# Order of the neighbour rankings and of the constant setup on VectorE in a fused graph-layer and attention kernel

## The edit

The setup step of VectorE, which ran right behind the ranking of tile 0, becomes a stage of its own at the planned time 52. Before, a ranking was planned every 10.6 us until it ran 16 tiles ahead of the fetches. Now tiles 0 to 2 are ranked 10.6 us apart, tiles 2 to 11 are 16 us apart, and the rest are spaced evenly (34.3 us) until the last is planned 39.3 us ahead of its planned fetches. The steps within a ranking are 1.15, 1.6 or 3.2 us apart. The loads of adjacency tiles follow their rankings. The other edits make the code general for other block shapes: with these shapes they emit the same operations, but the wait for the residual copies now uses a semaphore for each block.

```diff
     RANK = 2 * ROUNDS + 2
     AGG = 5
-    rank_time = [max(8 + 10.6 * g, gathered(g - IDX + 1) + 8) for g in range(TILES)]
+
+    AHEAD, PACE = 11, 16.0
+    rank_time = [8 + 10.6 * min(g, 2) + PACE * max(0, min(g, AHEAD) - 2) for g in range(TILES)]
+    for g in range(AHEAD + 1, TILES):
+        rank_time[g] = rank_time[AHEAD] + (gathered(TILES - 3) - 8 - rank_time[AHEAD]) * (g - AHEAD) / (TILES - 1 - AHEAD)
+    at(52, "setup", 0)
     for g in range(TILES):
-        step = 1.15 if rank_time[g] == 8 + 10.6 * g else 3.2
+        step = 1.15 if g < 3 else 1.6 if g < AHEAD else 3.2
         at(max(0.0, rank_time[g - 2] + 1.3) if g >= 2 else 0.1 * g, "adj_load", g)
         for s in range(RANK):
             at(rank_time[g] + step * s, "rank", g, s)
...
             for kind, k, *more in ORDER:
-                if kind == "pre_stat":
+                if kind == "setup":
+                    setup()
+                elif kind == "pre_stat":
...
                         dve.tensor_scalar(floor[:, k % IDX:k % IDX + 1], top[:, k % IDX, TOP:TOP + 1], 0.0, NEG,
                                           ALU.is_gt, ALU.mult).then_inc(floor_dve, 1)
-                        if k == 0:
-                            setup()
```

More of the change, by code:

```diff
@@ L31, in build @@
     SPLIT = [[(0, 4), (4, 8)] for b in range(B)]
+    HALVES = [(0, 4), (4, 8)]
     BLOCKS = [(b, lo, hi) for b in range(B) for lo, hi in SPLIT[b]]
     NB = len(BLOCKS)
+    first_block = {b: min(f for f in range(NB) if BLOCKS[f][0] == b) for b in range(B)}
+    last_block = {b: max(f for f in range(NB) if BLOCKS[f][0] == b) for b in range(B)}
     LAG = 2
-    JOBS = [(0, n) for n in range(NH)]
+    JOBS = [(f, n) for f in range(len(SPLIT[0]) - 1) for n in range(NH)]
     for b in range(B):
         for n in range(NH):
-            JOBS.append((2 * b + 1, n))
+            JOBS.append((last_block[b], n))
             if n < LAG and b > 0:
-                JOBS.append((2 * b, NH - LAG + n))
+                JOBS.append((first_block[b], NH - LAG + n))
             elif n >= LAG and b + 1 < B:
-                JOBS.append((2 * b + 2, n - LAG))
+                JOBS.append((first_block[b + 1], n - LAG))
     NJ = len(JOBS)
     JOB = {block_head: j for j, block_head in enumerate(JOBS)}
-    first_block = {b: 2 * b for b in range(B)}
-    last_block = {b: 2 * b + 1 for b in range(B)}
     width = lambda f: P * (BLOCKS[f][2] - BLOCKS[f][1])
@@ L175, in build @@
     RES_BLOCKS = [f for f in range(NB) if BLOCKS[f][0] < NH]
-    for r, (lo, hi) in enumerate(SPLIT[0]):
-        last = max(ready[f] for f in RES_BLOCKS if BLOCKS[f][1] == lo)
+    for r, (lo, hi) in enumerate(HALVES):
+        last = max(ready[f] for f in RES_BLOCKS if lo <= BLOCKS[f][1] < hi)
         at(last + 5, "res", r)
@@ L320, in build @@
         sx_stored = [sem(f"sx_stored{i}") for i in range(2)]
-        res_in = [sem(f"res_in{i}") for i in range(len(SPLIT[0]))]
+        res_in = [sem(f"res_in{i}") for i in RES_BLOCKS]
         v_pe, v_act = sem("v_pe"), sem("v_act")
@@ L346, in build @@
         gate_at = lambda f, k: len(GATE) * f + GATE.index(k) + 1
+        row_at = [0]
+        for f, n in JOBS:
+            row_at.append(row_at[-1] + 16 * (1 if width(f) == 512 else NE))
         RANKED = 2 * ROUNDS
@@ L432, in _ @@
                         sp.dma_start(resid[q, lo * P:hi * P], sx[k % 2][q, 0:w])\
-                          .then_inc(res_in[k - first_block[b]], 16)
+                          .then_inc(res_in[k], 16)
                 elif kind == "q_store":
@@ L460, in _ @@
                     sp.wait_ge(row_act, k + 1)
-                    sp.dma_start(q_st[k % 3][96:97, :, 0:nt * P].bitcast(F32)
-                                 .rearrange("a e (t c) -> a (e t) c", c=P),
-                                 mrow[0:NE * nt, :].bitcast(F32)).then_inc(row_in, 16)
+                    if nt == 4:
+                        sp.dma_start(q_st[k % 3][96:97, :, :].bitcast(F32).rearrange("a e (t c) -> a (e t) c", c=P),
+                                     mrow[:, :].bitcast(F32)).then_inc(row_in, 16)
+                    else:
+                        for e in range(NE):
+                            sp.dma_start(q_st[k % 3][96:97, e, 0:nt * P].bitcast(F32)
+                                         .rearrange("a (t c) -> a t c", c=P),
+                                         mrow[4 * e:4 * e + nt, :].bitcast(F32)).then_inc(row_in, 16)
                 elif kind == "rep_load":
@@ L612, in _ @@
                         if b < NH:
-                            act.wait_ge(res_in[k - 2 - first_block[b]], 16 * (b + 1))
+                            act.wait_ge(res_in[k - 2], 16)
                     act.activation(sx[k % 2][:, 0:w], ps[:, 0:w], ACT.Identity, bias=b_hl[:, :]).then_inc(sx_act, 1)
@@ L630, in _ @@
                 elif kind == "row_c":
-                    m = NE * width(JOBS[k][0]) // P
                     act.wait_ge(row_pe, k + 1)
-                    wait(act, row_in, 16 * k)
-                    act.activation(mrow[0:m, :], gbank("row_t", k)[0:m, 0:P], ACT.Copy)\
+                    wait(act, row_in, row_at[k])
+                    act.activation(mrow[:, :], gbank("row_t", k)[0:NE * 4, 0:P], ACT.Copy)\
                        .then_inc(row_act, 1)
@@ L675, in _ @@
                 elif kind == "res_c":
-                    lo, hi = SPLIT[0][k]
+                    lo, hi = HALVES[k]
                     act.wait_ge(res_pe, k + 1)
@@ L829, in _ @@
                 elif kind == "row_t":
-                    m = NE * width(JOBS[k][0]) // P
                     ps = opened("row_t", k)
                     pe.wait_ge(mx_dve, max_from[k + 1])
-                    pe.transpose(ps[0:m, 0:P], mx[k % 2][:, :, 0:m // NE].bitcast(F32), ident[:, :])\
+                    pe.transpose(ps[0:NE * 4, 0:P], mx[k % 2][:, :, :].bitcast(F32), ident[:, :])\
                       .then_inc(row_pe, 1)
@@ L840, in _ @@
                     if k == unit_from[group_from[j]]:
-                        pe.wait_ge(row_in, 16 * (j + 1))
+                        pe.wait_ge(row_in, row_at[j + 1])
                     ps = opened("score", k)
@@ L897, in _ @@
                 elif kind == "res":
-                    lo, hi = SPLIT[0][k]
+                    lo, hi = HALVES[k]
                     ps = opened(kind, k)
-                    pe.wait_ge(res_in[k], 16 * NH)
+                    for f in RES_BLOCKS:
+                        if lo <= BLOCKS[f][1] < hi:
+                            pe.wait_ge(res_in[f], 16)
                     mm(ps[:, 0:(hi - lo) * P], centre[:, :], resid[:, lo * P:hi * P], start=True, stop=True)\
@@ L1120, in _ @@
                     dve.wait_ge(tail_in, 32 * (k + 1))
-                    for r, (r_lo, r_hi) in enumerate(SPLIT[0]):
+                    for r, (r_lo, r_hi) in enumerate(HALVES):
                         if r_lo < hi and lo < r_hi:
```

## The program it belongs to

```python
def _L0_gnn_ref(A, X, W, b):
    mask = A != 0
    pri = -jnp.arange(N, dtype=jnp.float32)
    scores = jnp.where(mask, pri, neg_inf)
    vals, idx = jax.lax.top_k(scores, 25)
    feats = jax.vmap(lambda x, i: x[i])(X, idx)
    feats = jnp.where((vals > neg_inf)[..., None], feats, neg_inf)
    agg = feats.max(axis=2)
    agg = jnp.where((mask.sum(-1) <= 25)[..., None], jnp.maximum(agg, 0.0), agg)
    return relu(einsum('bnf,fo->bno', concatenate([X, agg], -1), W) + b)
...
x = x + _L0_gnn_ref(adj, _layernorm(x), W, b)
x = x + _L0_ffn_ref(_layernorm(x), ...)
# in _L0_ffn_ref: 4 heads, 4 experts each
scores = einsum('bnesd,bntd->bnest', q, k) * d ** 0.5 + causal
qkv = einsum('bnest,bntd->bnesd', softmax(scores), v)
# then a softmax gate over the experts, two layer norms, a 2-layer MLP, a gate over the heads
```

## Where the time went without the edit

| what | value |
|---|---|
| profiled execution | 2728.33 us, span 2726.5 us |
| busy PE / DVE / ACT / POOL | 73% / 69% / 62% / 59% of the span |
| mean granted TensorE clock | 0.859 of full speed |
| first indirect fetch starts | 19.55 us |
| from one indirect fetch to the next, undisturbed | 1.25 us, of which 0.94 busy |
| VectorE's setup step | starts at 41.91 us after 23.40 us idle, until the last weight load landed |
| last index row of the rankings (tile 63) | 1910.8 us |
| last indirect fetch starts | 2379.8 us |
| GpSimd idle before fetches: for agg / table store / index | 183.2 / 98.4 / 4.2 us |

### One profiled run, no edit

How to read it: one execution, slowest core, us unless ns; L and a number is a source line. 1 busy time by engine, 2 the same in 40 slices (tenths; PEclk the granted TensorE clock), 3 DMA queues, 4 the chain that set the end, 5 groups by cost and what they waited for, 6 DMA issues and landing times.

```text
span 2726.5 us, 33920 instructions
## 1 busy us (share of the span) xinstructions
PE 2003.3 (73%) x10858; PEld 1022.5 (38%) x10858; DVE 1873.8 (69%) x2739; ACT 1680.6 (62%) x3928; POOL 1616.6 (59%) x1632
## 2 busy tenths in 40 slices
PE   0013857776788787878887788887888788878985
PEld 0002423333444444334443434443444444444432
DVE  6998868775878687867777677867656465645442
ACT  0003636664777667766686666766777577867873
POOL 6675577777776776666564766655776676700000
PEclk9999757986888878988898888987899788988987
DMA  4446564666666646565644656645566456622210
GB/s 94 90 101 147 123 134 103 131 118 133 132 133 134 127 112 141 119 142 127 126 103 105 141 125 127 131 102 109 110 128 132 90 113 126 120 72 65 67 33 19
DMA packets 203208, 305.80 MB, mean 112 GB/s; under 512 B 44596, under 2 KB 103416, under 8 KB 203032
## 3 DMA queue, kind: packets, MB, share of 16 engines
q0 software_dynamic: 51200, 104.96, 26.6%
q1 hardware_dynamic: 151832, 198.68, 25.9%
HBM read 239.48 MB, written 62.95 MB: 111 GB/s over the span
## 4 chain that ended last, share of the span: by engine, by line
PE 41%; DVE 26%; ACT 14%; issue 9%; DMA 6%; SPq 3%; ACTq 0%; DVEq 0%; POOL 0%; POOLq 0%
PE PVO L861 8%; PE MX L818 7%; DVE mx L1053 7%; ACT MX L652 7%; PE G L845 6%; DVE top L999 4%; DVE score L1001 4%; PE PVO L758 4%; ACT probs L641 3%; DVE fetched L1011 3%; PE G L803 2%; DMA k_st<-sx_cols 2%; PE MX L825 2%; PE G L848 1%; DVE score L985 1%
## 5 line engine op out<-in xcount | busy, mean ns | idle before, releaser
L541 POOL DMA_INDIRECT fetched<-table,index x1600 | 1603.8, 1002 | 762.9 <-issue 477.1
L1053 DVE TENSOR_REDUCE mx<-MX 128x1 fp32r<-128x896 f32 (+6 forms) x704 | 719.3, 1025 | 517.9 <-PE MX L825 514.6
L641 ACT ACTIVATE probs<-G 128x512 f32<-128x512 f32 (+1 forms) x1216 | 682.1, 578 | 458.6 <-PE G L845 271.3
L652 ACT ACTIVATE MX<-MX,mx 128x128 f32<-128x128 f32 (+7 forms) x1024 | 735.5, 722 | 202.3 <-DVE mx L1053 198.2
L818 PE MATMUL MX<-k_st,q_st 96*128 96x512 f32 (+3 forms) x1536 | 541.5, 440 | 206.7 <-ACT MX L652 157.6
L845 PE MATMUL G<-q_st,k_st 97*128 97x512 f32 (+3 forms) x1536 | 618.0, 452 | 50.9 <-ACT probs L641 13.2
L758 PE MATMUL PVO<-still 128*128 128x256 bf16 x1438 | 430.7, 299 | 32.1 <-DMA k_st<-sx_cols 32.1
L818 PEld LDWEIGHTS MX<-k_st,q_st 96*128 96x128 f32 x1536 | 289.7, 226 | 305.8 <-ACT MX L652 217.2
L861 PE MATMUL PVO<-probs,v_sb 128*32 128x512 f32 (+3 forms) x3072 | 383.6, 575 | 14.7 <-ACT probs L641 13.7
L845 PEld LDWEIGHTS G<-q_st,k_st 97*128 97x128 f32 x1536 | 301.6, 216 | 111.2 <-ACT probs L641 26.8
L999 DVE MAX8 top<-score 128x8 f32<-128x1024 f32 x256 | 312.6, 1221 | 2.8
(11 more groups left out here) (150 smaller groups left out, 1594.9 us busy)
## 6 DMA issues: line engine op xcount, KB each, us to landing
q_st<-q_cols SPq DMA_DIRECT2D x192, 256.0 KB
adj_t<-in_adj SPq DMA_DIRECT2D x64, 512.0 KB
q_cols<-q_hl SPq DMA_DIRECT2D x64, 512.0 KB
fetched<-table,index POOLq DMA_INDIRECT x1600
rep<-sx_cols SPq DMA_DIRECT2D x256, 64.0 KB
k_st<-sx_cols SPq DMA_DIRECT2D x192, 64.0 KB
sx_cols<-sx_hl SPq DMA_DIRECT2D x16, 512.0 KB, 3.9
xa<-in_x SPq DMA_DIRECT2D x8, 512.0 KB, 7.3
```

Of the source, the lines that this page charges most:

```text
L541: pool.indirect_dma_start(fetched[k % 2][:, r, :], None, table[k // T][:, :], bass.IndirectOffsetOnAxis(ap=index[:, k % IDX, r:r + 1], axi ...
L641: act.activation(probs[k % NP][:, 0:ne * w], gbank("score", k)[:, 0:ne * w], ACT.Exp)\
L652: last = act.activation(MX[k % 2][:, base:base + n_cols], MX[k % 2][:, base:base + n_cols], ACT.Exp, bias=mx[j % 2][:, e, t:t + 1].bitcast ...
L1053: dve.tensor_reduce(mx[j % 2][:, e0:e0 + ne, t], src, AX.X, ALU.max, negate=True).then_inc(mx_dve, 1)
```

## Expected

VectorE was taken to bound the kernel up to about 200 us, then attention jobs across TensorE, ScalarE and VectorE. 45 us earlier, 15 given back and a little lost were stated as about 33 us net: 2696 us, range 2655 to 2728.

## On the chip

Run time went up by 0.62%.

The changed kernel takes 2743.07 us (median of 20 runs, 2736.07 to 2759.88), the kernel before 2729.01 us (20 runs, 2711.35 to 2742.2). The ratio is 1.0062, with a 95% interval of 1.0045 to 1.0079: slower by about 17 us. The profiled execution of the changed kernel took 2752.36 us, its span is 2750.5 us. It is one of the slower of its runs; before, it was 2728.33 us, near the median.

What follows compares the result with a forecast made beforehand.

Steps and rivals of the forecast that it cites:

- VectorE bounds the start: Up to about 200 us: VectorE 97% busy from 100 to 200 us, rankings far ahead of fetches, agg steps behind them.
- The head start reaches the end, but for a little: From the first blocks to the end: of 45 us earlier at the start, a little is lost in idle time.
- What a ranking costs beside attention: Rankings moved beside attention: up to 4 us each, at most 11% of matmul pace; four more cost about 10 us.
- the attention jobs: After the start, jobs passing between TensorE, ScalarE and VectorE set the pace.
- The sentence on the other side: Attention from 200 to 600 us absorbs the head start; ten rankings behind 1910 us cost 4 us each: about 2750 us; slower 0.14.
- The sum itself: Whole kernel: 45 us earlier at the start, 15 given back, a little lost in first blocks' idle time: about 33 net.
- The last index close before its fetches: Near the end: the last index now lies close before its fetches, which may cost some 5 us.

## Review

### Why the prediction was wrong

It forecast 2696 us, about 33 us faster; the kernel became 17 us slower.

**The main cause of the outcome.** The change takes some eight rankings of about 10 us each out of the time before block 1's graph layer, thins the middle by four more, and lets them fall beside the last four blocks. From the graph-layer result of block 11 to that of block 15 VectorE did 1.8 rankings before and 12.9 after, and the stretch went from 572 to 626 us. With those late rankings shortened (16 columns instead of 1024, all waits, loads and instructions kept) it took 577 us, and the kernel 2695.6 us, 34 us less than before. With the start of the kernel before left alone and only its rankings respaced, so that the last twelve stand as late as in the changed kernel and the middle is thinned, it took 627 us and the kernel 2768.7 us. So VectorE's own time in late rankings costs about 50 us, which is more than the head start of 44 us, of which 30 us were left at block 11. It works through waits: of the 49 us that shortening the late rankings saved in the stretch, 44 were waits of GpSimd for the neighbour maxima (agg), the index rows and the table.

**VectorE bounds the start, and the change takes off about 40 to 49 us there: right.** (The sum has 45.) The prediction put block 0 near 158 us and block 1 near 300 us; their graph-layer products start at 161.5 and 304.3 us, from 197.5 and 348.7 us. The 48 us for which GpSimd waited on VectorE in the first 350 us fell to 0.3.

**The head start reaches the end, but for a little: right for the setup step, too small a loss for the whole change.** Moving the setup step alone gave 18 us at block 0, 21 us at block 1 and 22 us at the end. The head start of the whole change, 44 us at block 1, was down to 30 us at block 11, before the late rankings begin to count.

**What a ranking costs beside attention: the step that failed.** The prediction took at most 4 us for each, by the matmul pace with and without rankings (4.41 and 4.97 per us), and charged about 10 us, for four rankings only: about the net number that leaves the first 200 us. By the traces some eight leave the time before block 1, and the end gets those and the four of the middle. Charging the net alone counts what is thinned out of the middle as a gain at the same price as what is added at the end. The runs show prices that differ by stretch:
- Taken out of the middle, next to nothing. With three rankings a block instead of four the five blocks from 1 to 6 took 693 us against 692. With nearly all ranking time cut from blocks 3 to 5, 84.5 us of VectorE work were worth 7 us, since the fetches set the pace there and not the attention jobs, as the prediction had it: GpSimd then issued them one after the other and waited for 1.7 of 402 us.
- Taken out of blocks 6 to 11, a part: 5.7 rankings fewer made them 4 to 10 us shorter, and 84.6 us of VectorE work cut from blocks 6 to 8 were worth 21 us.
- Added to blocks 1 to 6, about 9 us each: 6.2 rankings more made them 59 us longer. Nearly half of the added waits of GpSimd there were for the store of the table, so not all of this is shown to be VectorE's own time.
- Added to the last four blocks, where VectorE had room on the average (331 of 573 us busy), 53.4 us for 11.1 rankings: 4.8 us each. Against the 4 us of the prediction the price is nearly right, which is in part luck, since other stretches show from next to nothing to 9; the number is not: eleven, not four. That term of the sum, about 10 us, measured 53.

The sentence on the other side named this late cost (ten rankings behind 1911 us at 4 us each), but tied it to a head start that is absorbed. The late cost came, and most of the head start stayed.

**The sum itself.** Its terms, 45 less 15 less a little, give under 30 us and not the 33 it states. This slip of a few us does not change the sign.

**The last index close before its fetches, 5 us: not contradicted.** GpSimd did wait 20.7 us for the last index rows. With the last eight rankings planned up to 24 us sooner these waits were gone, but 16 us more of waits for agg took their place, and the four blocks became 8 us shorter, which is within what single executions differ by.

**Part of the late cost passes through TensorE's clock.** From block 11 to 15 TensorE issued the same matmuls in 504 us of busy time at a mean granted clock of 0.84 of full speed, and in 479 us at 0.88 once the rankings were shortened: about 25 of the 49 us show as slower matmuls, the rest as gaps. The three kernels with full late rankings that were measured had 0.83 to 0.84 in this stretch; five kernels without them, the kernel before among them, had 0.87 to 0.90. The mean is a mix of two levels, 1.2 and 2.4 GHz. TensorE's busy share was 80.5% (504 of 626) with the lower mean clock and 83% (479 of 577) with the higher. The Trainium skill, "TensorE: Matmul & The Clock Gate", section "What's actually happening", says that the gate passes half or all of the clock's pulses according to how busy TensorE has recently been. By that rule the gaps made by a late VectorE would lower the clock too; the two stretches agree with it, but no run held the clock fixed, so the order of cause is argued and not shown.

**Not settled.** From block 1 to 11 the changed kernel lost 14 us of its lead with 3.7 fewer rankings than before. This is not scatter: the four kernels with the same plan up to there (the changed one, the one with the last eight rankings sooner, and the two with shortened late rankings) reach block 11 at 1810 to 1812 us, with leads of 28 to 30 us, where the setup step moved alone reaches it at 1814 us from a lead half as large. From block 1 to 6 GpSimd waited 30 us for agg and the table store, 19 us before. No run isolates why.

### What to carry to other kernels

Work that is spread evenly in the plan is not spread evenly in cost: first find, stretch by stretch, which engine or queue sets the pace. A stretch that runs at the pace of the fetches gives next to nothing when VectorE is relieved and can still lose once more work is put there, and an engine at 58% busy may have no cheap room where others wait for its results in order. Separate the parts of a rescheduling before judging it: moving the setup step alone was worth 22 us, and the respacing beside it cost more than it brought. Charge moved work where it lands and credit it where it leaves, each at the price of its own stretch.

### What the runs showed of the hardware

Fetches that read one row are much dearer than fetches that read spread rows. Two kernels with shortened late rankings differ only in the tile that takes the maxima of these rankings, and so in the index rows of 12 of the 64 tiles. In the first, nearly all fetches of those tiles read the padding row, one 512-byte row of the table; in the second they use index rows of other, fully ranked tiles. The line of the fetch queue in their pages (packets, MB, share of 16 engines' span), first with one row (span 2948.6 us), then with spread rows (span 2697.5 us):

```profile
q0 software_dynamic: 51200, 104.96, 35.0%
```

```profile
q0 software_dynamic: 51200, 104.96, 25.5%
```

The same packets and bytes took 1032 us of each engine (0.350 x 2948.6) against 688 us (0.255 x 2697.5). By the packet records 304 of the 344 us more fall on the 300 fetches of the 12 tiles, which take 1.45 us of each engine instead of 0.44; the other 52 tiles make up the rest.

The 0.44 us is itself a mix, for a row of `adj` has 16 neighbours on the average and 25 entries, so the last entries of every tile name the padding row too. In the kernel before, in tiles 0 to 22, the first 14 fetches of a tile take 0.20 to 0.28 us of each engine and the 23rd and 24th 1.2 to 1.3 us. The trace does not hold the indices, so that the rise within a tile comes from the padding is argued; it fits the first of the two kernels above, where nearly all entries of the 12 tiles name the padding row and all fetches of such a tile but its first two and its last take 1.4 to 1.6 us. Two windows of the kernel before in which the fetch queue is the only one at work, from the middle and from the end of tile 1:

```profile
59.55:65.80 6.25, 0.00 (x0) 0.00 (x0) 6.08 (x10) 0.00 (x0) 4.73 (x6) 1.00 0.19 52
84.55:88.30 3.75, 0.00 (x0) 0.00 (x0) 3.75 (x5) 0.00 (x0) 2.96 (x3) 1.00 0.85 47
```

At about the same GB/s the DMA engines are 19% busy in the one and 85% in the other. So a fetch by one row takes five to six times what a fetch by spread rows takes, and the last 9 of the 25 fetches take 7.2 of the 11.3 us of a tile. No run gives the padding entries different rows.

With nearly all fetches of a tile on one row the rest of the program suffers. From 2180 to 2380 us, first with one row, then with spread rows:

```profile
2180.00:2380.00 200.00, 89.01 (x456) 44.16 (x458) 62.26 (x112) 75.17 (x187) 71.10 (x72) 0.68 0.73 68
```

```profile
2180.00:2380.00 200.00, 170.48 (x990) 87.93 (x993) 120.24 (x205) 153.40 (x358) 124.96 (x125) 0.92 0.52 116
```

The DMA engines are busier (0.73 against 0.52) while they move less (68 against 116 GB/s), and TensorE issues fewer than half the matmuls. The kernels ended at 2948.9 and 2695.6 us. An experiment that replaces data must keep the addresses spread as they were.
